# A graph layer on one core: digits in five pieces, ranking in 91 steps, ten buffers of fetched rows and eight of x

**Profiler page.** One profiled execution on the slowest core, in us unless ns is written; L12 is line 12 of the kernel. 1 busy time (PEld: TensorE's weight loads), 2 busy tenths in 40 slices (PEclk: granted clock), 3 DMA queues, 4 the chain that ended last, 5 costly groups with the idle time before them and its releaser, 6 DMA issues. The chain is left out here.

```text
span 1358.4 us, 28331 instructions
## 1 busy us (share of the span) xinstructions
PE 1134.7 (84%) x9095; PEld 937.3 (69%) x9095; DVE 936.1 (69%) x2811; ACT 879.4 (65%) x1889; POOL 842.8 (62%) x828
## 2 busy tenths in 40 slices
PE   1564899878999689999489957998989999989996
PEld 0352678756788567887367846787768877778785
DVE  7678748669477694785166415777678787877784
ACT  1412878669777697878368965575656766666674
POOL 3005757757477574777467627777667777777770
PEclk9975899979999899999689987999989999999998
DMA  5231557866468664666478835899989999999972
GB/s 123 50 93 51 142 140 189 202 182 169 127 179 201 194 171 127 180 179 179 135 217 264 242 109 165 287 320 303 297 284 313 317 317 309 315 311 304 314 247 105
DMA packets 136245, 283.65 MB, mean 209 GB/s; under 512 B 28452, under 2 KB 84150, under 8 KB 135606
## 3 DMA queue, kind: packets, MB, share of 16 engines
q0 software_dynamic: 45056, 108.54, 29.8%
q1 hardware_dynamic: 76980, 122.09, 29.3%
q10 hardware_dynamic: 14066, 51.21, 9.6%
HBM read 198.78 MB, written 106.69 MB: 225 GB/s over the span
## 5 line engine op out<-in xcount | busy, mean ns | idle before, releaser
L468 POOL DMA_INDIRECT xg<-in_x_dram,gidx x416 | 448.5, 1078 | 314.0 <-DVE gidx L704 120.1
L489 POOL DMA_INDIRECT yw<-y_by_slot,wbeg_i x392 | 383.9, 979 | 165.3 <-issue 144.7
L1267 ACT ACTIVATE sel<-sel,wgt 128x128 f32<-128x128 f16 x784 | 336.7, 512 | 198.0 <-DVE wgt L884 188.1
L928 PE MATMUL pY<-W,hT 128*128 x1664 | 441.0, 389 | 13.9 <-ACT yb L1247 10.9
L928 PEld LDWEIGHTS pY<-W,hT 128*128 128x128 f32 x1664 | 290.8, 195 | 42.7 <-issue 19.3
L1233 ACT ACTIVATE h<-xg,nmr,rstd 128x256 f32<-128x256 f32 x416 | 246.6, 593 | 18.5 <-DVE nmr L746 18.5
L1247 ACT ACTIVATE yb<-pY 128x512 f32<-128x512 f32 x208 | 124.3, 597 | 133.7 <-PE pY L928 105.7
L1055 PE MATMUL pT<-identf,h 128*128 128x128 f32 x832 | 166.9, 283 | 50.5 <-ACT hT L1240 47.7
L928 PE MATMUL pY<-yw,sel 128*128 128x256 f32 (+1 forms) x784 | 198.6, 397 | 1.6
L928 PE MATMUL pT<-yw,sel 128*128 128x256 f32 x784 | 196.8, 394 | 1.3
L732 DVE BATCH_NORM_STATS2 st<-xg 128x6 f32<-128x256 f32 x416 | 162.8, 413 | 20.3 <-DMA xg<-in_x_dram,gidx 19.4
(11 more groups left out here) (210 smaller groups left out, 1442.9 us busy)
## 6 DMA issues: line engine op xcount, KB each, us to landing
y_by_slot<-yb SPq DMA_DIRECT2D x208, 258.0 KB, 3.2
xs<-in_x_dram SPq DMA_DIRECT2D x97, 512.0 KB, 7.4
out_dram<-ob ACTq DMA_DIRECT2D x97, 512.0 KB
ST<-digits SPq DMA_DIRECT2D x4, 2734.4 KB
xg<-in_x_dram,gidx POOLq DMA_INDIRECT x416, 3.7
yw<-y_by_slot,wbeg_i POOLq DMA_INDIRECT x392, 5.9
W<-in_L_gnn_weights_dram SPq DMA_DIRECT2D x2, 896.0 KB, 14.1
ST<-digits SPq DMA_DIRECT2D x4, 195.3 KB
```

The lines of the kernel that those rows point to most:

```text
L468: pool.indirect_dma_start(xg[:, k, :], None, x, bass.IndirectOffsetOnAxis(ap=gidx[:, c:c + 1], axis=0), bounds_check=last_node, oob_is_err ...
L489: pool.indirect_dma_start(yw[0:CAP, j, w, :, :].rearrange("p r c -> p (r c)"), None, y_dram[:, :], bass.IndirectOffsetOnAxis(ap=wbeg_i[0:C ...
L928: return pe.matmul(o, a, b, skip_group_check=True, **k)
L1267: act.activation(sel[:, s % 2, a, :], sel01[:, s % 3, :, a], ACT.Copy, scale=wgt[:, s % 2, a:a + 1]).then_inc(s_sel, 1)
```

**Timings so far.**

| quantity | value |
|---|---|
| time, median of 3 runs (lowest to highest) | 1361.78 us (1360.81 to 1369.45) |
| the profiled execution: its time, its span | 1359.81 us, 1358.4 us |
| PE, DVE, ACT, POOL busy over the span | 84%, 69%, 65%, 62% |
| 200 to 400 us (gather stage): PE, DVE, ACT, POOL busy | 180.53, 141.60, 154.89, 133.52 us |
| the same stretch: DMA share, GB/s | 0.65, 174 |
| 1000 to 1200 us (closing stage): PE, DVE, ACT, POOL busy | 187.27, 153.61, 129.06, 147.80 us |
| the same stretch: DMA share, GB/s | 0.93, 311 |
| first gather, last gather's statistics, first fetch, last fetch start | 114.1, 781.0, 803.3, 1322.1 us |
| granted TensorE clock: 80 to 120 us, 200 to 400 us, 1000 to 1200 us | 0.52, 0.97, 0.98 |

**Task.**

```python
def reference(x, src, dst, edge_type_7, L0_gnn_weights):
    edge_index = jnp.stack([src, dst])
    h = jnp.maximum(_layernorm(x, axis=-1), 0.0)
    x = x + _L0_gnn_ref(h, edge_index, edge_type_7, L0_gnn_weights)
    return x

def _L0_gnn_ref(x, edge_index, edge_type, weights):
    n = x.shape[0]
    row, col = (edge_index[0], edge_index[1])
    index = row * 7 + edge_type
    num_seg = n * 7
    gathered = x[col]
    sums = jax.ops.segment_sum(gathered, index, num_segments=num_seg)
    cnt = jax.ops.segment_sum(jnp.ones((index.shape[0],), x.dtype), index, num_segments=num_seg)
    mean = sums / jnp.maximum(cnt, 1.0)[:, None]
    return mean.reshape(n, -1) @ weights
```

**Modification.** The broadcast read of a group's digits becomes five reads with a semaphore each, so that `hot_rows` can take each piece as it lands; in groups 2 and 3 the pieces are spread over the steps. The run tables are read once onto 29 partitions, and VectorE's copies spread them to four quarters of the partitions. The ticks of the preparation are packed from 99 to 91: `gram`, `rank` and `equal` start four ticks sooner, look-ups follow each other every three ticks instead of four, and the permutation starts eight sooner. The first clearing of `xg` moves from GpSimd to ScalarE. In the closing stage `RS` goes from 8 to 10 and `XR` from 12 to 8. The diff without its unchanged lines:

```diff
-RS = 8
-XR = 12
+RS = 10
+XR = 8
-    TICKS = 99
+    TICKS = 91
-                boffX = sb("boffX", [P, NB], F32, tables)
-                acX = sb("acX", [P, NB], F32, tables)
-                apX = sb("apX", [P, NB], F32, tables)
+                boffX = sb("boffX", [32, NB], F32, tables)
+                acX = sb("acX", [32, NB], F32, tables)
+                apX = sb("apX", [32, NB], F32, tables)
+        s_xclear = sem("s_xclear")
-        s_st = sem("s_st")
+        s_st = [sem(f"s_st{q}") for q in range(5)]
-        INITS = 11
+        INITS = 10
-            def digits_in(g):
+            def digits_in(g, q):
+                c = slice(q * TG * EP // 5, (q + 1) * TG * EP // 5)
-                    sp.dma_start(ST[lo:hi, 0:TG * EP], hl_dram[a, g:g + 1, :].to_broadcast([hi - lo, TG * EP])
-                                 ).then_inc(s_st, 16)
+                    sp.dma_start(ST[lo:hi, c], hl_dram[a, g:g + 1, c].to_broadcast([hi - lo, TG * EP // 5])
+                                 ).then_inc(s_st[q], 16)
-            digits_in(0)
+            for q in range(5):
+                digits_in(0, q)
-            digits_in(1)
+            for q in range(5):
+                digits_in(1, q)
-                for w in range(4):
-                    q = slice(32 * w, 32 * w + RUNS + 1)
-                    sp.dma_start(boffX[q, :], run_dram[0, 0:RUNS + 1, 0:NB]).then_inc(s_rget, 16)
-                    sp.dma_start(acX[q, :], run_dram[1, 1:RUNS + 2, 0:NB]).then_inc(s_rget, 16)
-                    sp.dma_start(apX[q, :], run_dram[1, 0:RUNS + 1, 0:NB]).then_inc(s_rget, 16)
+                q = slice(0, RUNS + 1)
+                sp.dma_start(boffX[q, :], run_dram[0, 0:RUNS + 1, 0:NB]).then_inc(s_rget, 16)
+                sp.dma_start(acX[q, :], run_dram[1, 1:RUNS + 2, 0:NB]).then_inc(s_rget, 16)
+                sp.dma_start(apX[q, :], run_dram[1, 0:RUNS + 1, 0:NB]).then_inc(s_rget, 16)
-                if (2 * i + 2) % CH == 64 and 2 <= (2 * i + 2) // CH + 2 < GROUPS:
-                    digits_in((2 * i + 2) // CH + 2)
+                if (2 * i + 2) % CH in (48, 56, 64, 72, 80) and 2 <= (2 * i + 2) // CH + 2 < GROUPS:
+                    digits_in((2 * i + 2) // CH + 2, ((2 * i + 2) % CH - 48) // 8)
-            for t, val in ((xg, 0.0), (gkey, -1.0)):
+            for t, val in ((gkey, -1.0),):
+                    pool.wait_ge(s_xclear, R // 2)
-                v.wait_ge(s_st, 48 * (g + 1))
+                v.wait_ge(s_st[q], 48 * (g + 1))
-                if 38 <= k < 38 + 4 * NLOOK and k % 4 == 2:
-                    pick(g, (k - 38) // 4)
-                if k == 64:
+                if 36 <= k < 36 + 3 * NLOOK and k % 3 == 0:
+                    pick(g, (k - 36) // 3)
+                if k == 56:
-                if 65 <= k < 65 + 3 * NEB:
-                    (hot_slots, hot_chunks, hot_values)[(k - 65) % 3](g, (k - 65) // 3)
-                if k == 98:
+                if 57 <= k < 57 + 3 * NEB:
+                    (hot_slots, hot_chunks, hot_values)[(k - 57) % 3](g, (k - 57) // 3)
+                if k == 90:
-                v.wait_ge(s_rget, 192)
+                v.wait_ge(s_rget, 48)
-                    link(v.tensor_copy(boffT[q, :], boffX[q, :].rearrange("p (s w) -> p s w", w=4)[:, :, w]))
-                    link(v.tensor_copy(daT[q, :], acX[q, :].rearrange("p (s w) -> p s w", w=4)[:, :, w]))
+                    link(v.tensor_copy(boffT[q, :], boffX[:, :].rearrange("p (s w) -> p s w", w=4)[:, :, w]))
+                    link(v.tensor_copy(daT[q, :], acX[:, :].rearrange("p (s w) -> p s w", w=4)[:, :, w]))
-                if 26 <= k < 26 + NGRAM:
-                    gram(g, k - 26)
-                if 29 <= k < 29 + NGRAM:
-                    rank(g, k - 29)
-                if 36 <= k < 36 + 4 * NLOOK and k % 4 == 0:
-                    look(g, (k - 36) // 4)
-                if 68 <= k < 68 + 3 * NEB:
-                    permute(g, (k - 68) // 3, (k - 68) % 3)
+                if 22 <= k < 22 + NGRAM:
+                    gram(g, k - 22)
+                if 25 <= k < 25 + NGRAM:
+                    rank(g, k - 25)
+                if 35 <= k < 35 + 3 * NLOOK and k % 3 == 2:
+                    look(g, (k - 35) // 3)
+                if 60 <= k < 60 + 3 * NEB:
+                    permute(g, (k - 60) // 3, (k - 60) % 3)
+            act.wait_ge(s_init, 3)
+            for n in range(R // 2):
+                act.activation(xg[:, 2 * n:2 * n + 2, :].rearrange("p k c -> p (k c)"), zeros16[:, :], ACT.Copy
+                               ).then_inc(s_xclear, 1)
-                if 27 <= k < 27 + NGRAM:
-                    equal(g, k - 27)
+                if 23 <= k < 23 + NGRAM:
+                    equal(g, k - 23)
```

**Predicted.** The prediction took GpSimd to pace the closing stage and TensorE to be busy nine tenths of the gather stage; -10 closing, -6 gather and -3 preparation gave 1361.8 - 19 = 1343 us, range 1325 to 1363.

**Effect.** Change in run time: -4.7%.

The kernel after takes 1299.94 us (median of 4 executions, 1296.57 to 1308.15) against 1365.35 us (4 executions, 1360.81 to 1369.45) for the kernel before: a ratio of 0.953, interval 0.947 to 0.959. The forecast was 1343 us, with a range of 1325 to 1363.

A forecast was written before the change was run, and what follows sets the result against it.

The forecast's parts named there:

- the single reads of the run tables: Reading the run tables once, with the copies behind the reads, was taken to lie off the path: 0 us.
- the digits in pieces for the first group alone: First group's preparation: VectorE waits 3.0 us for digits; pieces and earlier ranking together take perhaps 3 us off digit and look-up waits.
- GpSimd's 17.4 us of waiting for late index tables: Gather stage: GpSimd's waits at the three later group boundaries, of which about a third shows at the end: -6 us.
- a table eight steps sooner: Gather stage: decoding the index table eight steps sooner, at about 1.9 us each, covers a boundary's 5.8 us: -6 us overall.
- GpSimd's 20.5 us wait for a freed buffer: Closing stage: ten buffers of fetched rows instead of eight remove half of this wait, about -10 us.
- group 0's preparation: Start of the kernel: digits in pieces and more ranking ahead of the first look-up save perhaps 3 us.
- the moved clearing: Clearing of the gather buffers, taken to lie off the path: 0 us.
- The four moved reads of x: Closing stage: if DMA engines set its pace, these 512 KB reads cost about 7 us; kernel about 1372 us, slower 0.08.

**Why the prediction was wrong.**

The change took 65 us off 1365 us, where I had forecast 19 off 1362. The main cause is that the kernel before held up its stores of products and, at two group boundaries, its gathers: reads that nobody was waiting for stood in SyncE's list and on the DMA engines in front of them, the six pairs of product buffers ran full, ScalarE and VectorE stood still, and TensorE lost 47.7 us waiting for ScalarE in the gather stage (6.3 us after the change). With the two kinds of reads changed alone (the digits in pieces, the run tables read once), the kernel took 1314.4 us against 1362.8 us beside it, 48 us less, and its gather stage took 640.2 us, as in the kernel after (640.1) and not as before (689.2).

Step by step:

- The prediction put the single reads of the run tables off the path, at 0. This failed. Nobody waits for the tables, but twelve reads of 44.4 KB kept SyncE busy for 21.9 us, and a store behind them could not be issued. With the tables read four times again the new kernel took 15 us more, and its gather stage 20.2 us more. I had looked at who waits for the data and not at who waits behind the request.
- It counted the digits in pieces for the first group alone, where VectorE waits 3.0 us for them, and the reads of the later groups for nothing. The first half was right: that wait is gone, and the first gather started 3.5 us sooner with the two kinds of reads alone. The second half failed. Nobody waits for the later digits either, but with the reads of groups 1 to 3 whole again the new kernel took 29 us more, and its gather stage 31.7 us more. Stores behind such a read took 14.4 us to land instead of 3.2.
- It took GpSimd's 17.4 us of waiting for late index tables as the gather stage's loss, 5.8 us at each of three boundaries, and a third of it, 6 us, as what a table eight steps sooner would save. The wait was real (two waits, of 8.8 and 8.6 us; a step took 1.6 us by the 416 gathers, not 1.9) and its cause misread. With the old 99 ticks in the new kernel there was no such wait; with the later digits whole again and 91 ticks there was none either, yet TensorE lost 26.4 us in two stalls. The table was late because VectorE stood still ahead of it. The gather stage gained 49.1 us instead of 6, and with the old ticks it took 640.5 us, so the ticks have no share in that. VectorE's waits for look-ups in it grew from 16.2 to 58.7 us with the packed ticks, without a cost in its length.
- It expected ten buffers to remove half of GpSimd's 20.5 us wait for a freed buffer, -10 us. This is not shown. The wait did go (16.7 to 2.2 us in 300 us of the stage), but in the two traces compared 56 blocks left in 300 us before and after, while a read of x landed in 9.3 us instead of 7.7 us: there it was not GpSimd that set the pace. In four further traces with ten buffers 58 blocks left and the closing stage took 547 to 549 us, against 555 to 563 us in the three with eight; in a fifth it took 567 us. With the old buffers in the new kernel the time was 0.9 us more by the medians and 7 us by the ratios, which cannot be told from nothing. Whether the DMA engines (93% busy) or TensorE (93%) set the pace is open.
- It gave group 0's preparation 3 us and the moved clearing 0. The preparation gained 10.1 us: 3.5 by the reads, 4.0 by the clearing moved to ScalarE (first gather at 110.6 us without and 106.6 us with it) and 2.6 by the packed ticks (106.6 to 104.0).
- The four moved reads of x, the way to a slower kernel that it named, are not measured alone, as both kinds of buffers were put back together (1300.8 us).

In the traces the preparation gained 10.1 us and the gather stage 49.1, of the 62 to 65 us by which the times differ. The remaining 3 to 6 us are not placed: they may be the closing stage's, whose length varies by 20 us between traces with the same buffers.

**What to carry to other kernels.**

For every transfer in an engine's list ask not only who waits for its data but what stands behind it: an early read that nobody needs yet can hold up a store whose buffer everybody needs. In a profile such a stall shows as a few long waits of a busy engine, and as landings far above a transfer's usual time; read the longest wait beside the total. Spread a large prefetch over the steps that it has. A wait that goes when buffers are added is no gain yet: compare how much work leaves in the same time, and in more than one execution.

**What the runs showed of the hardware.**

**A read of 29 rows held SyncE at the rate of one DMA engine.** From the sixth on, each of the twelve reads of 29 rows (44.4 KB) held SyncE for 1.7 to 3.0 us in the kernel before, 2.4 us by the mean, which is 19 GB/s (2.0 to 2.7 us with the tables read four times in the new kernel); the closing stage moves 311 GB/s over 16 engines, 19 GB/s each. Cut into 28 rows and one, the same reads were issued in 0.25 to 0.41 us, and the 15 us that they had cost were gone. That a 29-row read sits on a single engine is inferred from the rate; no row shows the engines apart. The Trainium skill, page "DMA: Bandwidth & Descriptors", section "Why a DMA increments its semaphore by 16 and not by 1", says that a transfer uses the largest number of engines up to 16 that divides the outer dimension of both its sides, which is 1 for 29 and 14 for 28; the two runs agree with it.

**Another queue is not another path.** The digits of groups 1 to 3 read whole cost 29 us from SyncE's queue; with those of groups 2 and 3 issued from ScalarE's, about 20 us of it stayed (gather stage 663.7 us, against 671.8 and, in the kernel after, 640.1). In five pieces at the same moment on SyncE's queue the digits of groups 2 and 3 cost 17 us. Only in pieces spread over 32 steps did they leave no long stall in the trace.

**A GpSimd memset stretched a VectorE operation.** The first operation of VectorE after the loads, 100x500 int32, took 5.99 us in the kernel before while GpSimd cleared `xg`, and 1.78 us in the kernel after; an operation of the same form later took 0.42 us. With the two kinds of reads changed alone, which leaves the clearing on GpSimd, it took 5.84 us, and with the clearing on ScalarE and the same 99 ticks 1.86 us. Kernel before, VectorE and then GpSimd in order of time:

```profile
5.65 5.99 DVE L531 TENSOR_SCALAR t_a<-src_i 100x500 int32<-100x500 int32 x1 [3.89 <-DMA dst_i<-in_dst_dram]
```

```profile
5.45 0.28 POOL L451 TENSOR_SCALAR_AFFINE_SELECT ident<-ones 128x128 f16<-128x128 f16 x1
...
6.55 4.36 POOL L455 MEMSET xg<- 128x5120 f32 x1
10.86 0.52 POOL L455 MEMSET gkey<- 128x512 f32 x1
```

GpSimd was at work without a gap when VectorE's operation began; that ended at 11.64 us, 0.26 us after the last memset, and in the kernel after 0.29 us after the last one there. The Trainium skill, page "SBUF — State Buffer", section "SBUF: two separate sides", says that VectorE and GpSimd share a pair of ports under an exclusive lock, which whichever starts first holds for its whole instruction while the other is blocked. The rows fit that, and VectorE's operation was held through several instructions of GpSimd in a row.
